# A GRU step whose r * n + input becomes one VectorE scan over interleaved pairs, with the candidate's input products made for four steps at once

## What was changed

r gets a second, zero column beside each of its own, so that `r` is pairs (0, r). The candidate's state part and input part become the even and odd elements of one PSUM tile `ps_n`, of which there are two, each with four steps (`Q = 4`). One `tensor_tensor_scan` over 128 elements runs state = data0 * state + data1 over them: the even element gives 0 * state + n's state part, the odd one r * (n's state part) + n's input part, and tanh reads the odd elements. The candidate's input products are made for four steps, 64 columns, at a time, 24 matmuls for eight steps in place of 12 of 128 columns. The schedules of the input products and of the gate's products over the steps change with it.

```diff
--- before.py
+++ after.py
@@ -46,12 +46,14 @@
 NI = N // WIN
 C = DK * B
 GC = TW * B
-INPUTS = (1, 2, 2, 2, 3, 2, 0, 0)
-SPLITS = (3, 5, 6, 7)
-
-
-AT_HSUM, AT_HSIG, AT_HSILU, AT_ZSIG, AT_ZSILU, AT_GATED, AT_Y = 1, 2, (2, 3), 4, (4, 5), 6, 7
-AT_GATE_Z = (1, 2, 3)
+INPUTS = (0, 1, 1, 2, 2, 2, 0, 0)
+CANDIDATE_INPUTS = (1, 1, 1, 1, 1, 1, 2, 0)
+SPLITS = (4, 5, 6, 7)
+Q = 4
+
+
+AT_HSUM, AT_HSIG, AT_HSILU, AT_ZSIG, AT_ZSILU, AT_GATED, AT_Y = 1, 2, (2, 3), 3, (4, 5), 6, 7
+AT_GATE_Z = (1, 2)
 KS = 6
 EARLY_SLOTS = 3
 UP, DOWN = float(2 ** KS), float(2 ** -KS)
@@ -934,10 +936,9 @@
         x_hi = [[sb(f"x_hi{r}{f}", [D1, TW, B], F16) for f in range(2)] for r in range(2)]
         x_lo = [[sb(f"x_lo{r}{f}", [D1, TW, B], F16) for f in range(2)] for r in range(2)]
 
-        r = [sb(f"r{c}", [D, C]) for c in range(CH)]
+        r = [sb(f"r{c}", [D, C, 2]) for c in range(CH)]
         z = [sb(f"z{c}", [D, C]) for c in range(CH)]
         zc = [sb(f"zc{c}", [D, C]) for c in range(CH)]
-        t1 = [sb(f"t1{c}", [D, C]) for c in range(CH)]
         cand = [sb(f"cand{c}", [D, C]) for c in range(CH)]
         new = [sb(f"new{c}", [D, C]) for c in range(CH)]
         kept = [sb(f"kept{c}", [D, C]) for c in range(CH)]
@@ -969,15 +970,14 @@
 
 
         ps_rz = [[psum(f"ps_rz{c}{f}", [P, 2, DK, TW, B]) for f in range(2)] for c in range(CH)]
-        ps_nx = [[psum(f"ps_nx{c}{f}", [P, DK, TW, B]) for f in range(2)] for c in range(CH)]
-        ps_ns = [psum(f"ps_ns{c}", [P, BANK // B, B]) for c in range(CH)]
+        ps_n = [[psum(f"ps_n{c}{q}", [P, Q, C, 2]) for q in range(TW // Q)] for c in range(CH)]
         ps_g = psum("ps_g", [P, BANK])
         ps_z = ps_g[0:D, :].rearrange("d (k t) -> d k t", k=2)
         ps_y = ps_g[:, 0:RUN * D].rearrange("p (r d) -> p r d", r=RUN)
 
         gate_preparation(nc, a, sem, wz_hi, wz_lo, wout, shift, shift_up, ps_g)
-        weight_preparation(nc, a, sem, wh_hi, wh_lo, wx_hi, wx_lo, ps_rz, ps_nx,
-                           zeros=h_lo + h_hi + state + x_lo[0] + x_lo[1], ones_row=h_hi,
+        weight_preparation(nc, a, sem, wh_hi, wh_lo, wx_hi, wx_lo, ps_rz, ps_n[0][0][0:D, 0, 0:2, 0],
+                           zeros=r + h_lo + h_hi + state + x_lo[0] + x_lo[1], ones_row=h_hi,
                            ones=x_hi[0] + x_hi[1])
 
         block = ctx.enter_context(nc.Block())
@@ -1110,7 +1110,7 @@
 
 
                 act.wait_ge(sem(f"r_ready{c}"), s + 1)
-                act.activation(by_gru(r), ps_rz[c][f][0:D, 0, :, j, :], ACT.Sigmoid, scale=DOWN).then_inc(
+                act.activation(r[c][:, :, 1].rearrange("d (k b) -> d k b", k=DK), ps_rz[c][f][0:D, 0, :, j, :], ACT.Sigmoid, scale=DOWN).then_inc(
                     sem(f"r_done{c}"), 1)
                 act.wait_ge(sem(f"z_ready{c}"), s + 1)
                 act.activation(by_gru(z), ps_rz[c][f][0:D, 1, :, j, :], ACT.Sigmoid, scale=DOWN).then_inc(
@@ -1118,7 +1118,7 @@
                 act.activation(by_gru(zc), ps_rz[c][f][0:D, 1, :, j, :], ACT.Sigmoid, scale=-DOWN).then_inc(
                     sem(f"zc_done{c}"), 1)
                 act.wait_ge(sem(f"t2_done{c}"), s + 1)
-                act.activation(by_gru(cand), ps_rz[c][f][0:D, 0, :, j, :], ACT.Tanh, scale=DOWN).then_inc(
+                act.activation(cand[c][:, :], ps_n[c][j // Q][0:D, j % Q, :, 1], ACT.Tanh, scale=DOWN).then_inc(
                     sem(f"cand_done{c}"), 1)
 
             def gate_step(m, f, j):
@@ -1158,18 +1158,13 @@
         def _(dve):
             def step(c, i, f, j):
                 s = i * WIN + f * TW + j
-                def by_gru(t):
-                    return t.rearrange("d (k b) -> d k b", k=DK)
-
 
 
                 dve.wait_ge(sem(f"r_done{c}"), s + 1)
                 dve.wait_ge(sem(f"n_ready{c}"), s + 1)
-                dve.tensor_tensor(by_gru(t1[c][:, :]), ps_ns[c][0:D, 0:DK, :], by_gru(r[c][:, :]),
-                                  ALU.mult).then_inc(sem(f"t1_done{c}"), 1)
-                dve.wait_ge(sem(f"t1_done{c}"), s + 1)
-                dve.tensor_tensor(ps_rz[c][f][0:D, 0, :, j, :], ps_nx[c][f][0:D, :, j, :], by_gru(t1[c][:, :]),
-                                  ALU.add).then_inc(sem(f"t2_done{c}"), 1)
+                pairs = ps_n[c][j // Q][0:D, j % Q, :, :].rearrange("d c e -> d (c e)")
+                dve.tensor_tensor_scan(out=pairs, data0=r[c][:, :, :].rearrange("d c e -> d (c e)"), data1=pairs,
+                                       initial=0.0, op0=ALU.mult, op1=ALU.add).then_inc(sem(f"t2_done{c}"), 1)
 
                 dve.wait_ge(sem(f"z_done{c}"), s + 1)
                 dve.tensor_tensor(kept[c][:, :], z[c][:, :], state[c][:, :], ALU.mult)
@@ -1240,24 +1235,33 @@
                 slot = c * DK + k
                 r = slot // 2
                 w = slot * G3 + g
-                out = (ps_rz[c][f][:, g, k] if g < 2 else ps_nx[c][f][:, k]).rearrange("p t b -> p (t b)")
+                out = ps_rz[c][f][:, g, k].rearrange("p t b -> p (t b)")
 
                 place = (g % 2) * DK + k
                 first = place % (BANK // GC) == 0
                 hi, lo = (x[r][f][:, :, :].rearrange("d t b -> d (t b)") for x in (x_hi, x_lo))
                 pe.matmul(out, wx_hi[:, w, :], hi, start=first, stop=False, skip_group_check=True)
                 pe.matmul(out, wx_lo[:, w, :], hi, start=False, stop=False, skip_group_check=True)
-                return pe.matmul(out, wx_hi[:, w, :], lo, start=False, stop=g == 2, skip_group_check=True)
+                return pe.matmul(out, wx_hi[:, w, :], lo, start=False, stop=False, skip_group_check=True)
+
+            def candidate_input(c, f, q, k):
+
+                r, w = (c * DK + k) // 2, (c * DK + k) * G3 + 2
+                out = ps_n[c][q][:, :, k * B:(k + 1) * B, 1]
+                hi, lo = (x[r][f][:, q * Q:(q + 1) * Q, :] for x in (x_hi, x_lo))
+                pe.matmul(out, wx_hi[:, w, :], hi, start=(k == 0), stop=False, skip_group_check=True)
+                pe.matmul(out, wx_lo[:, w, :], hi, start=False, stop=False, skip_group_check=True)
+                pe.matmul(out, wx_hi[:, w, :], lo, start=False, stop=False, skip_group_check=True)
 
             def product(c, f, j, g, part, slots=range(DK)):
 
                 for k in slots:
-                    out = ps_rz[c][f][:, g, k, j, :] if g < 2 else ps_ns[c][:, k, :]
+                    out = ps_rz[c][f][:, g, k, j, :] if g < 2 else ps_n[c][j // Q][:, j % Q, k * B:(k + 1) * B, 0]
                     w = (c * DK + k) * G3 + g
                     cols = slice(k * B, (k + 1) * B)
                     if part == "hi":
 
-                        pe.matmul(out, wh_hi[:, w, :], h_hi[c][:, cols], start=(g == 2 and k == 0), stop=False,
+                        pe.matmul(out, wh_hi[:, w, :], h_hi[c][:, cols], start=False, stop=False,
                                   skip_group_check=True)
                         pe.matmul(out, wh_lo[:, w, :], h_hi[c][:, cols], start=False, stop=False, skip_group_check=True)
                     else:
@@ -1298,7 +1302,7 @@
                     parts = [(k, wz, h, n) for k in range(2)
                              for n, (wz, h) in enumerate(((wz_hi, 0), (wz_lo, 0), (wz_hi, 1)))]
                     p = AT_GATE_Z.index(j)
-                    for k, wz, h, n in parts[p * 2:p * 2 + 2]:
+                    for k, wz, h, n in parts[p * 3:p * 3 + 3]:
                         last = pe.matmul(ps_z[:, k].rearrange("d (b t) -> d b t", b=B), wz[:, k, :], xg[f][:, :, h, :],
                                          start=(n == 0), stop=(n == 2))
                     if j == AT_GATE_Z[-1]:
@@ -1309,7 +1313,7 @@
 
             def iteration(i, m, last):
                 for f in range(2):
-                    ahead = [(g, k) for g in range(G3) for k in range(DK)] if not (last and f == 1) else []
+                    ahead = [(g, k) for g in range(2) for k in range(DK)] if not (last and f == 1) else []
                     for j in range(TW):
                         for c in range(CH):
                             state_products(c, i, f, j)
@@ -1317,6 +1321,11 @@
                                 for r in range(2):
 
                                     pe.wait_ge(sem(f"x_split{r}"), i * 4 + 2 * f + 4)
+                            for n in range(sum(CANDIDATE_INPUTS[:j]), sum(CANDIDATE_INPUTS[:j + 1])):
+                                if n < DK:
+                                    candidate_input(c, f, 1, n)
+                                elif ahead:
+                                    candidate_input(c, 1 - f, 0, n - DK)
                             for g, k in ahead[sum(INPUTS[:j]):sum(INPUTS[:j + 1])]:
                                 input_part(c, 1 - f, g, k)
                         if m is not None:
@@ -1330,8 +1339,9 @@
             for r in range(2):
                 pe.wait_ge(sem(f"x_split{r}"), 2)
             for c in range(CH):
-                for g in range(G3):
-                    for k in range(DK):
+                for k in range(DK):
```

(5 more changed lines are left out.)

## The computation

```python
def step(hprev, gxt):                       # gxt: the input products, made from x
    gh = hprev @ whh.T + bhh
    r = jax.nn.sigmoid(gxt[:, :h] + gh[:, :h])
    z = jax.nn.sigmoid(gxt[:, h:2 * h] + gh[:, h:2 * h])
    n = jnp.tanh(gxt[:, 2 * h:] + r * gh[:, 2 * h:])
    hn = (1.0 - z) * n + z * hprev
    return (hn, hn)
...
fwd = _bigru(x_inner, f_wih_fw, f_whh_fw, ..., f_wih_rv, f_whh_rv, ...)
bwd = jnp.flip(_bigru(jnp.flip(x_inner, 1), b_wih_fw, ..., b_whh_rv, ...), 1)
y = jax.nn.silu(fwd + bwd) * jax.nn.silu(z)
y = jnp.einsum('bld,cd->blc', y, w_out).reshape(B, H, W, C)
return x + y
```

## The kernel as it stood

| | before |
|---|---|
| median of 3 runs | 8569.81 us (8558.06 to 8570.66) |
| the profiled execution: its time, span | 8543.23 us, 8541.4 us |
| TensorE matmul busy | 7061.7 us (83%) |
| VectorE busy | 5992.0 us (70%) |
| ScalarE busy | 5037.3 us (59%) |
| granted TensorE clock from the 17th of 40 slices on | 5 tenths |
| chain that ended last, by engine | PE 40%, ACT 10%, DVE 9% |

### One profiled run, no edit

How to read it: one execution, slowest core, us unless ns; L and a number is a source line. 1 busy time by engine, 2 the same in 40 slices (tenths; PEclk the granted TensorE clock), 3 DMA queues, 4 the chain that set the end, 5 groups by cost and what they waited for, 6 DMA issues and landing times.

```text
span 8541.4 us, 284396 instructions
## 1 busy us (share of the span) xinstructions
PE 7061.7 (83%) x106306; PEld 5535.2 (65%) x106306; DVE 5992.0 (70%) x22162; ACT 5037.3 (59%) x17252; POOL 1924.5 (23%) x1708
## 2 busy tenths in 40 slices
PE   8888888888888885777777777777888898888988
PEld 5555555555555554666666666666777777777777
DVE  5666666666676764666666666666888888888887
ACT  6666666666666663555555555555555555565555
POOL 5655655655665660000000000000000000000000
PEclk9888888888888885555555555555555555555555
DMA  0111111111111111000000000000111111111111
GB/s 22 18 17 17 21 17 17 17 17 17 17 17 17 17 17 26 17 17 17 16 16 17 17 17 16 15 17 23 56 52 54 55 55 55 53 53 55 55 55 54
DMA packets 481061, 245.16 MB, mean 29 GB/s; under 512 B 317407, under 2 KB 451423, under 8 KB 479169
## 3 DMA queue, kind: packets, MB, share of 16 engines
q1 hardware_dynamic: 480804, 242.66, 12.5%
HBM read 143.48 MB, written 99.09 MB: 28 GB/s over the span
## 4 chain that ended last, share of the span: by engine, by line
PE 40%; ACT 10%; DVE 9%; issue 2%; DMA 0%; ACTq 0%; DVEq 0%
PE ps_rz L1260 10%; PE ps_rz L1264 7%; PE ps_rz L1262 6%; DVE new L1179 4%; DVE h_hi L1181 4%; ACT z L1116 4%; ACT cand L1121 3%; PE ps_g L1283 3%; PE ps_ns L1260 3%; PE ps_ns L1262 3%; PE ps_ns L1264 3%; PE ps_g L1302 2%; ACT zc L1118 2%; PE ps_rz L1248 1%; PE ps_rz L1250 1%
## 5 line engine op out<-in xcount | busy, mean ns | idle before, releaser
L1260 PE MATMUL ps_rz<-h_hi,wh_hi 97*128 97x16 f16 x18432 | 1586.3, 177 | 995.6 <-DVE h_hi L1181 937.9
L1260 PEld LDWEIGHTS ps_rz<-h_hi,wh_hi 97*128 97x128 f16 x18432 | 1215.8, 104 | 1571.1 <-DVE h_hi L1181 1555.7
L1262 PE MATMUL ps_rz<-h_hi,wh_lo 97*128 97x16 f16 x18432 | 1539.1, 174 | 0.0
L1103 ACT ACTIVATE hist<-state 96x64 f32<-96x64 f32 x2304 | 736.1, 319 | 1064.8 <-DVE state L1183 1064.8
L1262 PEld LDWEIGHTS ps_rz<-h_hi,wh_lo 97*128 97x128 f16 x18432 | 1242.5, 105 | 0.0
L1168 DVE TENSOR_TENSOR t<-ps_ns,r 96x64 f32<-96x64 f32 x2304 | 508.7, 221 | 1020.6 <-ACT r L1113 1020.6
L1264 PE MATMUL ps_rz<-h_lo,wh_hi 96*128 96x16 f16 x18432 | 1215.7, 176 | 0.0
L1260 PE MATMUL ps_ns<-h_hi,wh_hi 97*128 97x16 f16 x9216 | 1047.6, 174 | 0.0
L1262 PE MATMUL ps_ns<-h_hi,wh_lo 97*128 97x16 f16 x9216 | 1047.4, 174 | 0.0
L588 DVE TENSOR_REDUCE part_max<-ps_s 128x1 f32<-128x512 f32 x512 | 353.8, 691 | 846.5 <-PE ps_s L782 844.5
L414 POOL TENSOR_TENSOR p_lo<-kept_full,p_hi 128x512 fp32r<-128x512 f32 x640 | 825.2, 1301 | 469.6 <-ACT p_hi L487 293.1
(11 more groups left out here) (166 smaller groups left out, 19731.6 us busy)
## 6 DMA issues: line engine op xcount, KB each, us to landing
state_scratch<-hist SPq DMA_DIRECT2D x288, 192.0 KB, 2.1
xw<-xhat_scratch SPq DMA_DIRECT2D x288, 96.0 KB, 2.0
h_fw<-state_scratch SPq DMA_DIRECT2D x144, 192.0 KB, 2.9
h_rv<-state_scratch SPq DMA_DIRECT2D x144, 192.0 KB, 2.8
xT<-in_xT SPq DMA_DIRECT2D x16, 864.0 KB, 15.7
x_raw<-in_x SPq DMA_DIRECT2D x16, 864.0 KB, 5.5
x_scratch<-norm SPq DMA_DIRECT2D x16, 864.0 KB, 4.7
xhat_scratch<-xhT SPq DMA_DIRECT2D x16, 864.0 KB, 14.9
```

The lines of the kernel that those rows point to most:

```text
L1103: act.activation(hist[c][:, f, :, :, j], state[c][:, :].rearrange("d (k b) -> d k b", k=DK), ACT.Copy).then_inc(sem(f"hist_done{c}"), 1)
L1260: pe.matmul(out, wh_hi[:, w, :], h_hi[c][:, cols], start=(g == 2 and k == 0), stop=False, skip_group_check=True)
L1262: pe.matmul(out, wh_lo[:, w, :], h_hi[c][:, cols], start=False, stop=False, skip_group_check=True)
```

## Expected

The prediction took each step's loop through three engines as the bound, with the z branch limiting tanh's gain to 0.05 us. Over 2,304 steps that is 115 us off; it forecast 8,458 us, range 8,415 to 8,550 us.

## Measured

Faster: a run takes 1.4% less time than it did.

The changed kernel takes 8437.6 us (median of 4 runs, 8422.54 to 8448.46), the kernel before 8563.93 us over the same comparison (4 runs). The ratio is 0.9862, 95% interval 0.9844 to 0.988, so the change saves about 118 us by the ratio, and 126 us by the difference of the two medians.

What follows compares the result with a forecast made beforehand.

Steps and rivals of the forecast that it cites:

- That the step is a loop and tanh the place where two branches meet: Each of 2,304 steps, 2.26 us as seen, loops through all three engines; r and z branches meet at tanh.
- Which branch holds tanh after the change: Ahead of tanh: the z branch would hold it at 6001.04, the r branch allowing 6001.02; it started at 6001.09 before.
- The scan's duration: On VectorE, 128 elements in one operation: 0.29 us at the plain rate, 0.42 us if each element costs double.
- The size: Whole kernel: 0.05 us a step over 2,304 steps, 115 us saved; forecast time 8,458 us.
- What TensorE has left in the steps with the gate's products: On TensorE before the r sigmoid: about 0.2 us free, to which the new schedule adds about 0.06 us of work.

## Afterwards

### Why the prediction was right, and the steps that it mis-sized

The main cause: one scan of 425 ns on VectorE takes the place of two dependent operations that needed 483 ns from first start to last end (median of all steps), and tanh, which starts 34 ns after VectorE is done in both kernels, comes 0.052 us earlier. The recurrence, from its first r sigmoid to its last, fell from 5204.8 to 5091.5 us, 0.049 us in each of 2,303 steps. With the scan alone put back to two operations, and the matmuls and their schedule left as changed, the recurrence took 5220.6 us and the kernel 1.0025 times the time before: the whole gain is the scan's.

- **That the step is a loop and tanh the place where two branches meet.** Right. The r sigmoid and VectorE are one branch, the products for z and the two z sigmoids the other. With the scan over half its elements (292 ns) the recurrence became 27 us shorter than with the change; with four of z's matmuls left out 20 us; with both 273 us. After the change the two branches are level within about 0.012 us, and shortening one of them buys next to nothing.
- **Which branch holds tanh after the change.** Wrong. The prediction let the r branch gain 0.07 us and the z branch stop tanh at 0.05, because it took the 0.12 us between the two z sigmoids as the distance to tanh too. With the halved scan, which is done well before, tanh starts 0.104 us after the second z sigmoid and 0.705 us after the r sigmoid; the z branch would have allowed 0.064 us. The r branch gained only 0.052 us: VectorE is 58 ns shorter, and the scan starts 6 ns later, as the r sigmoid that writes every second element takes 226 ns in place of 219, a cost that the prediction did not have. So the scan holds tanh, at 0.717 us after the r sigmoid. Leaving out four of z's matmuls confirms it, as the z sigmoids came 0.107 us earlier and tanh only 0.002. That the gain came out at 0.05 us all the same is luck in part: 0.07 was too much for one branch and 0.05 too little for the other.
- **The scan's duration.** Estimated at 0.42 us, if an element costs twice that of a plain operation; measured 425 ns. The halved scan's 292 ns put a price on an element: 133 ns for 64, 2.08 ns each, where the plain operations of 64 and 256 elements (221 and 415 ns) give 1.01 ns. The fixed part is the same, about 0.16 us. The Trainium skill, page "DVE: opcode table, instruction layouts, handler registers and perf-mode slots", section "Datapath and trigger behaviour", says that the scan runs at half throughput; the trace agrees, 2.08 ns against 1.01 ns.
- **The size.** Forecast 115 us off and 8,458 us; measured 113 us in the recurrence, and 8437.6 us. The prediction's own sum, 8569.81 less 115, gives 8,455 us, 3 us under its forecast. Of what is left, 6 us are the kernel before, whose median became 8563.93 us with a fourth run. The rest is within what the attention stage varies by between profiled executions, where the first r sigmoid came at 3280 to 3318 us in eight kernels; that it is this stage in the timed runs too is likely, not shown.
- **What TensorE has left in the steps with the gate's products.** This term was mis-sized. The prediction added 0.06 us of work to a gap of about 0.2 us. In the trace, the time from the first input product to the last gate product's start grew from 0.81 to 1.02 us, 0.21 us, and the gap is gone: the state's first matmul starts when the last gate product has been fed, and these steps take 2.24 us where the others take 2.21, some 288 x 0.03 = 9 us in all. The mistake is in the price of a 64-column matmul: it was taken as half of a 128-column one, but it writes every second element of PSUM, and in that layout the matmuls follow each other at 0.104 to 0.107 us, as 128 dense columns do. With the two parts laid apart in PSUM (and two VectorE operations in place of the scan) the same matmuls came 0.05 us apart. With the gate's products spread over three steps and the scan kept, the steps were even at 2.20 to 2.21 us. The Trainium skill, page "SBUF — State Buffer", section "Door 1: The DMA port swizzle", says that PSUM has 8-byte cachelines of two fp32 values and that non-contiguous PSUM access slows matmuls. The trace agrees for these 64-column matmuls, 0.104 to 0.107 against 0.05 us; the 16-column products with the state keep 0.027 us in both layouts.

What stays open: with two operations in place of the scan the step took 2.267 us and not the 2.260 of the kernel before, with the candidate's parts interleaved or apart in PSUM alike. The r sigmoid, which writes every second element of its SBUF tile in both, took 224 ns in place of 219, and tanh started 5 to 6 ns later after it; that may be the cause, but it wasn't tried alone. It makes the scan's own gain slightly larger (129 us) than that of the whole change (113 us). Nor is it known why step lengths are multiples of 6.67 ns, or why the steps without gate work fell by one such notch, from 2,206.7 to 2,200.0 ns, under two unrelated edits: z's matmuls left out, and the gate's products spread.

### What to carry to other kernels

In a loop through several engines, write down for the instruction where two branches join how far each branch lets it go; the smaller of the two is the gain, whatever the faster engine saves, and once the branches are level only cutting both pays (27 and 20 us alone, 273 us together). To see which branch binds, compare its distance to the joining instruction with the distance in a kernel where it surely binds: 0.116 us behind the second z sigmoid looked like back to back, and 0.104 was. When an operation replaces two, count its elements and their dependence: here twice the elements at twice the price each still beat two dependent operations of 0.22 us. Count the operations that feed it as well: the wider r tile made the r sigmoid 7 ns longer. And when a new layout interleaves data for one engine, price the matmuls that write it by the layout and not by their columns.

### What the runs showed of the hardware

- A VectorE scan over fp32 pairs in PSUM: 292 ns for 64 elements, 425 ns for 128; 2.08 ns an element and about 0.16 us fixed.
- Matmuls of 64 columns at the 1.2 GHz level of the clock (5 tenths granted): 0.104 to 0.107 us apart when they write every second fp32 element of PSUM, 0.05 us when they write neighbours. The 16-column matmuls with the state show no such cost: 0.027 us in both layouts.
- Two ScalarE operations of 64 elements that wait for nothing: 0.12 us from the first z sigmoid's start to the second's, but 0.104 us from the second's to tanh's. Tanh starts 33 to 34 ns after the end of the VectorE operation when it waits for that.
- In this loop through three engines, 18,317 of 18,424 steps in eight traces last a multiple of 6.67 ns, to within 0.75 ns. Savings of a few ns a step show as a whole notch or not at all.
- A stage that a change doesn't touch can move the total by as much as a small effect: two kernels with the same recurrence of 5220.6 us had ratios of 1.0025 and 0.9993.
